# Two experts: every row through both, against rows sorted into nine blocks of one expert each

## What was changed

`experts` becomes two passes over the rows. `place_rows` projects, adds the residual, takes the statistics and scores each row, and gives each row a place in a scratch tensor of 9 x 512 slots: rows of expert 0 from the first slot upwards, rows of expert 1 from the last slot downwards. The counts come from one matmul against a triangle of ones and one against all ones. Each row goes to its slot with its mean, its 1/deviation and its row number (515 numbers) by an indirect DMA that GpSimd issues, 128 rows each; the 512 slots between the two kinds get empty rows by four more. `expert_blocks` then reads nine blocks of 512 slots; a block holds rows of one expert (and empty rows). The block's weights are blended on the chip from the two experts' weights by the block's 0/1 mask, ScalarE scaling one and VectorE adding the other; only the last block, which is always expert 1's and is taken first, uses them as they are. Both activations are computed for a block and blended likewise. Each tile's rows are sent to their places in the output by an indirect DMA by their row numbers; empty rows carry a number out of range and are dropped.

```diff
 
 TIE = -2.0 ** -25
+BLOCKS = SUPERS + 1
+SLOTS = BLOCKS * SUPER * P
+ROW, MEAN, RSTD, ROW_ID = MODEL + 3, MODEL, MODEL + 1, MODEL + 2
...
+def place_rows(nc, x2, mixed, proj, b_proj, w_router, slots, front_blocks):
...
+        @block.sync
+        def _(sp):
+            sp.dma_start(bias_raw[:], b_proj.rearrange("(a n) -> a n", a=1).to_broadcast([3, MODEL])).then_inc(bias_in, 16)
+            for s in range(SUPERS):
+                u = s % 2
+                cols = slice(s * SUPER * P, (s + 1) * SUPER * P)
+                if s >= 2:
+                    sp.wait_ge(projected, (s - 1) * SUPER)
+                sp.dma_start(mixed_t[u][:], mixed[:, cols].rearrange("(k p) q -> p k q", p=P)).then_inc(mixed_in[u], 16)
+                if s >= 4:
+                    sp.wait_ge(row_stored[s % 4], s // 4 * SUPER * 16)
+                sp.dma_start(rows_t[s % 4][:, :, 0:MODEL], x2[cols, :].rearrange("(r p) n -> p r n", p=P)).then_inc(x_in[s % 4], 16)
+                if s == 0:
+                    for e in range(EXPERTS):
+                        sp.dma_start(router[e][:], w_router[e:e + 1, :].to_broadcast([P, MODEL])).then_inc(small_in, 16)
+
...
+                u = s % 4
+                pool.wait_ge(placed, s + 1)
+                for r in range(SUPER):
+                    t = s * SUPER + r
+                    at = bass.IndirectOffsetOnAxis(ap=place_rows_t[:, t:t + 1], axis=0)
+                    pool.indirect_dma_start(slots, at, rows_t[u][:, r, :], None, bounds_check=SLOTS - 1,
+                                            oob_is_err=False).then_inc(row_stored[u], 16)
+            pool.wait_ge(placed, SUPERS + 1)
+            for r in range(SUPER):
+                at = bass.IndirectOffsetOnAxis(ap=spare_places[:, r:r + 1], axis=0)
+                pool.indirect_dma_start(slots, at, spare_row[:], None, bounds_check=SLOTS - 1,
+                                        oob_is_err=False).then_inc(spare_stored, 16)
+            for u in range(4):
+                pool.wait_ge(row_stored[u], SUPERS // 4 * SUPER * 16)
+            pool.wait_ge(spare_stored, SUPER * 16)
...
+        @block.tensor
+        def _(pe):
+            def project(s):
+                pe.wait_ge(mixed_in[s % 2], s // 2 * 16 + 16)
+                for r in range(SUPER):
+                    n = s * SUPER + r
+                    if n >= 2:
+                        pe.wait_ge(x_added, n - 1)
+                    bank = ps_x[n % 2]
+                    for k in range(KT):
+                        pe.matmul(bank[:], mixed_t[s % 2][:, k, r * P:(r + 1) * P], proj[:, k, :], start=(k == 0), stop=False)
+                    pe.matmul(bank[:], bias_ones[:], bias[:], start=False, stop=True).then_inc(projected, 1)
+                    if s >= 2 and r == 1:
+                        count(s - 2)
+
+            def count(s):
+                pe.wait_ge(masked, s + 1)
+                if s:
+                    pe.wait_ge(placed, s)
+                cols = slice(s * SUPER, (s + 1) * SUPER)
+                pe.matmul(ps_places[:], earlier[:], in_front[:, cols], start=True, stop=False)
+                pe.matmul(ps_places[:], every[:], counts[:, cols], start=False, stop=True).then_inc(counted, 1)
+
+            pe.wait_ge(bias_ready, 1)
+            pe.wait_ge(consts, 3)
+            for s in range(SUPERS):
+                project(s)
+            for s in (SUPERS - 2, SUPERS - 1):
+                count(s)
+            pe.wait_ge(placed, SUPERS)
+            pe.matmul(ps_places[:, 0:1], every[:], counts[:, TILES:TILES + 1], start=True, stop=True).then_inc(counted, 1)
+
+        @block.scalar
+        def _(act):
+            for s in range(SUPERS):
+                act.wait_ge(var_ready, s + 1)
+                act.activation(std[:], var_eps[:], ACT.Sqrt).then_inc(std_ready, 1)
+                for r in range(SUPER):
+                    act.activation(centred[:, r, :], rows_t[s % 4][:, r, 0:MODEL], ACT.Identity, bias=minus_mean[:, r:r + 1])
+                act.drain()
+                if s:
+                    act.wait_ge(scored_all, s)
+                act.wait_ge(std_ready, 2 * s + 2)
+                for r in range(SUPER):
+                    act.activation(normed[:, r, :], centred[:, r, :], ACT.Copy,
+                                   scale=rows_t[s % 4][:, r, RSTD:RSTD + 1]).then_inc(normed_ready, 1)
+
+        @block.vector
+        def _(dve):
+            def add(s):
+                rows = rows_t[s % 4]
+                dve.wait_ge(x_in[s % 4], s // 4 * 16 + 16)
+                for r in range(SUPER):
+                    row = rows[:, r, 0:MODEL]
+                    dve.wait_ge(projected, s * SUPER + r + 1)
+                    dve.tensor_tensor(row, row, ps_x[r % 2][:], ALU.add).then_inc(x_added, 1)
+                    dve.drain()
+                    dve.bn_stats(stats[:, r, :], row)
+                    dve.drain()
+                    dve.bn_aggr(rows[:, r, MEAN:MEAN + 2], stats[:, r, :])
+                dve.drain()
+                if s:
+                    dve.wait_ge(normed_ready, s * SUPER)
+                dve.tensor_scalar(minus_mean[:].rearrange("p (r a) -> p r a", a=1), rows[:, :, MEAN:MEAN + 1], -1.0, None, ALU.mult)
+                dve.tensor_copy(rows[:, :, ROW_ID:ROW_ID + 1].bitcast(I32),
+                                row_ids[:, s * SUPER:(s + 1) * SUPER].rearrange("p (r a) -> p r a", a=1))
+                dve.tensor_scalar(var_eps[:].rearrange("p (r a) -> p r a", a=1), rows[:, :, RSTD:RSTD + 1], LN_EPS, None, ALU.add)
+                dve.drain().then_inc(var_ready, 1)
+
+            def invert(s):
+                dve.wait_ge(std_ready, 2 * s + 1)
+                dve.reciprocal(rows_t[s % 4][:, :, RSTD:RSTD + 1], std[:].rearrange("p (r a) -> p r a", a=1)).then_inc(std_ready, 1)
+
+            def choose(s):
+                cols = slice(s * SUPER, (s + 1) * SUPER)
+                for r in range(SUPER):
+                    dve.wait_ge(normed_ready, s * SUPER + r + 1)
+                    dve.drain()
+                    for e in range(EXPERTS):
+                        dve.tensor_tensor_reduce(scored[e][:], normed[:, r, :], router[e][:], 1.0, 0.0, ALU.mult, ALU.add,
+                                                 score[e][:, r:r + 1])
+                dve.drain().then_inc(scored_all, 1)
+                dve.tensor_tensor(gap[:], score[0][:], score[1][:], ALU.subtract)
+                dve.drain()
+                dve.tensor_scalar(in_front[:, cols], gap[:], TIE, None, ALU.is_ge)
+                for r in range(SUPER):
+                    t = s * SUPER + r
+                    dve.drain()
+                    dve.tensor_tensor(counts[:, t + 1:t + 2], counts[:, t:t + 1], in_front[:, t:t + 1], ALU.add)
+                dve.drain().then_inc(masked, 1)
+
+            def place(s):
+                cols = slice(s * SUPER, (s + 1) * SUPER)
+                dve.tensor_scalar(behind[:], in_front[:, cols], -1.0, 1.0, ALU.mult, ALU.add)
+                dve.drain()
+                dve.tensor_tensor(behind[:], behind[:], from_back[:, cols], ALU.mult)
+                dve.drain()
+                dve.wait_ge(counted, s + 1)
+                dve.tensor_tensor(places[:], behind[:], ps_places[:], ALU.add)
+                dve.drain()
+                dve.tensor_copy(place_rows_t[:, cols], places[:])
+                dve.drain().then_inc(placed, 1)
+
+            dve.wait_ge(consts, 3)
+            dve.tensor_copy(row_ids[:], iotas[0][:])
+            dve.tensor_copy(from_back[:], iotas[0][:])
+            dve.tensor_copy(spare_from[:], iotas[1][:])
+            dve.tensor_copy(block_starts[:], iotas[2][:])
+            dve.memset(spare_row[:, ROW_ID:ROW_ID + 1].bitcast(I32), NO_ROW)
+            dve.drain()
+            dve.tensor_scalar(from_back[:], from_back[:], -1.0, float(SLOTS - 1), ALU.mult, ALU.add)
+            dve.wait_ge(bias_in, 16)
+            split_bias(dve, bias_raw, bias_parts, bias, ident).then_inc(bias_ready, 1)
+            add(0)
+            invert(0)
+            dve.wait_ge(small_in, EXPERTS * 16)
+            for s in range(1, SUPERS):
+                add(s)
+                choose(s - 1)
+                invert(s)
+                if s >= 2:
+                    place(s - 2)
+            choose(SUPERS - 1)
+            place(SUPERS - 2)
+            place(SUPERS - 1)
+            dve.wait_ge(counted, SUPERS + 1)
+            dve.tensor_scalar(places[:], spare_from[:], ps_places[:, 0:1], None, ALU.add)
+            dve.tensor_scalar(front_blocks[:], block_starts[:], ps_places[:, 0:1], None, ALU.is_lt)
+            dve.drain()
+            dve.tensor_copy(spare_places[:], places[:])
+            dve.drain().then_inc(placed, 1)
...
+def expert_blocks(nc, slots, front_blocks, a_t, b_t, bias_a, b_b, ident, out):
...
+        block_a = sb("f_block_a", [P, KT, FF])
+        block_b = sb("f_block_b", [P, FF_BLOCKS, MODEL])
+        bias_b = [sb(f"f_bias_b{e}", [P, MODEL]) for e in range(EXPERTS)]
```

(270 more changed lines are left out.)

156 lines of the change are left out of this document (68 added, 88 removed).

## What the kernel has to compute

```python
    # end of _L1_xattn_ref
    return out @ Wp + bp
    ...
def _L1_ffn_ref(x, Wg, W0a, b0a, W0b, b0b, W1a, b1a, W1b, b1b):
    scores = softmax(einsum('bsh,eh->bse', x, Wg), axis=-1)
    top_expert = argmax(scores, axis=-1)
    h0 = gelu(einsum('bsh,fh->bsf', x, W0a) + b0a, approximate=False)
    out0 = einsum('bsf,hf->bsh', h0, W0b) + b0b
    h1 = relu(einsum('bsh,fh->bsf', x, W1a) + b1a)
    out1 = einsum('bsf,hf->bsh', h1, W1b) + b1b
    mask0 = (top_expert == 0)[..., None]
    return out0 * mask0 + out1 * (1.0 - mask0)
    ...
    x = x + _L1_xattn_ref(_layernorm(x), ctx_2048, ...)
    x = x + _L1_ffn_ref(_layernorm(x), Wg, W0a, b0a, W0b, b0b, W1a, b1a, W1b, b1b)
```

## The kernel as it stood

| | before |
|---|---|
| median of 3 runs | 6456.6 us |
| profiled execution | 6448.81 us |
| its span in the trace | 6447.1 us |
| TensorE busy | 5805.9 us (90%) |
| VectorE busy | 4025.4 us (62%) |
| ScalarE busy | 3680.9 us (57%) |
| GpSimd busy | 1052.1 us (16%) |
| TensorE clock granted, mean | 0.954 of full speed |
| first load of the groups' data, in the trace | at 5358.94 us |

### One profiled run, no edit

One profiled execution on the slowest core, in us unless ns is written; L12 is line 12 of the kernel. 1 busy time (PEld: TensorE's weight loads), 2 busy tenths in 40 slices (PEclk: granted clock), 3 DMA queues, 4 the chain that ended last, 5 costly groups with the idle time before them and its releaser, 6 DMA issues. The chain is left out here.

```text
span 6447.1 us, 98965 instructions
## 1 busy us (share of the span) xinstructions
PE 5805.9 (90%) x27490; PEld 2165.4 (34%) x27490; DVE 4025.4 (62%) x11026; ACT 3680.9 (57%) x5075; POOL 1052.1 (16%) x1046
## 2 busy tenths in 40 slices
PE   8995978597779999999999999999999987999999
PEld 5552334242322222222222222222222223444444
DVE  6773341244778888888888888888888863122211
ACT  2221031011169999999899989998999981011110
POOL 6771000012512021202110211111011100000000
PEclk9997999798999999999999999999999998999999
DMA  3332101422320111011011101110111002000000
GB/s 99 98 102 93 38 18 59 148 59 66 81 43 22 25 27 20 22 26 28 17 26 26 25 19 24 27 24 19 25 27 23 22 13 106 20 31 22 26 7 13
DMA packets 327969, 260.16 MB, mean 40 GB/s; under 512 B 224502, under 2 KB 241174, under 8 KB 327336
## 3 DMA queue, kind: packets, MB, share of 16 engines
q1 hardware_dynamic: 327464, 254.19, 15.8%
HBM read 159.12 MB, written 52.02 MB: 33 GB/s over the span
## 5 line engine op out<-in xcount | busy, mean ns | idle before, releaser
L2025 ACT ACTIVATE x_expd<-x_ps_s,x_k_step_h 128x1024 f32<-128x1024 f32 x2048 | 2280.7, 1116 | 21.7 <-PE x_ps_s L1963 11.0
L2098 DVE TENSOR_SCALAR x_levels<-x_expd 128x1024 bf16<-128x1024 f32 x2048 | 1519.4, 743 | 40.8 <-ACT x_expd L2025 32.0
L2086 DVE CUSTOM_DVE_ANT_0 x_larger<-x_ps_side,x_gaps 128x512 bf16<-128x512 f32 x2008 | 1386.0, 690 | 68.0 <-PE x_ps_side L1944 47.4
L2037 ACT ACTIVATE x_gaps<-x_ps_side 128x512 f32<-128x512 f32 x2008 | 1194.4, 595 | 179.0 <-PE x_ps_side L1932 154.5
L1963 PE MATMUL x_ps_s<-x_q_aug,x_k_aug 102*128 102x512 bf16 x4096 | 1089.3, 386 | 54.7 <-ACT x_expd L2025 53.3
L1981 PE MATMUL x_ps_d<-x_expd,x_ones 128*32 128x512 f32 x8208 | 1095.6, 611 | 0.0
L1944 PE MATMUL x_ps_side<-x_k_peak,x_q_peak 96*128 96x512 bf16 x2008 | 797.1, 397 | 86.3 <-DVE x_part_peak L2086 80.7
L1932 PE MATMUL x_ps_side<-x_k_peak,x_q_peak 96*128 96x512 bf16 x2008 | 779.2, 388 | 82.5 <-issue 57.1
L1944 PEld LDWEIGHTS x_ps_side<-x_k_peak,x_q_peak 96*128 96x128 bf16 x2008 | 193.9, 97 | 1309.1 <-DVE x_part_peak L2086 1226.3
L1963 PEld LDWEIGHTS x_ps_s<-x_q_aug,x_k_aug 102*128 102x128 bf16 x4096 | 393.3, 99 | 601.0 <-ACT x_expd L2025 276.7
L2393 ACT ACTIVATE f_inner<-f_ps_a,f_bias_a 128x512 f32<-128x512 f32 x128 | 88.0, 687 | 668.6 <-PE f_ps_a L2343 668.5
(11 more groups left out here) (309 smaller groups left out, 5269.7 us busy)
## 6 DMA issues: line engine op xcount, KB each, us to landing
a_x<-in_x SPq DMA_DIRECT2D x64, 256.0 KB, 3.8
x_q_peak<-qT SPq DMA_DIRECT2D x32, 384.0 KB
x_k_aug<-kT SPq DMA_DIRECT2D x32, 384.0 KB
x_exp_sum<-inverses SPq DMA_DIRECT2D x33, 256.0 KB
a_c<-in_ctx SPq DMA_DIRECT2D x32, 256.0 KB, 4.0
a_graw<-kernel_padded SPq DMA_DIRECT2D x32, 256.0 KB, 4.0
base<-a_x SPq DMA_DIRECT2D x32, 256.0 KB, 2.9
hidden<-a_hid SPq DMA_DIRECT2D x32, 256.0 KB, 2.9
```

The source lines that it names most:

```text
L2025: act.activation(expd[n % RING][:], ps_s[n % 2][:], ACT.Exp, bias=LN_P_LEVELS, scale=k_step_h[:, kt:kt + 1]).then_inc(exp_ready, 1)
L2037: act.activation(gaps[g % 2][:], bank, ACT.Abs).then_inc(gap_used, 1)
L2086: dve.tensor_tensor_reduce(larger[g % 2][:], bank, gaps[g % 2][:], 0.5, LOWEST, ALU.add, ALU.max, part_peak[:, tile, pair:pair + 1]).then_ ...
L2098: dve.tensor_scalar(levels[n % LEVEL_RING][:], expd[n % RING][:], ROUNDER, ROUNDER, ALU.add, ALU.subtract).then_inc(rounded, 1)
```

## Timing with the edit

Run time went down by 4.9%.

The changed kernel takes 6138.91 us (median of 4 runs, 6134.6 to 6142.01), against 6453.13 us for the kernel before, timed beside it (4 runs). The ratio is 0.9513, 95% interval 0.9499 to 0.9528: 314 us less.

The account below looks back on a forecast made before the run. TensorE was taken to bound the last stage, at 1088 us. Blocks 562 us, placing pass 195 us and barrier 5 us sum to 762 us, a gain of 326 us: 6130 us, range 6070 to 6220.

Parts of the forecast that it names:

- The blocks: Nine blocks of experts: 60 us each, 540 us, plus some 22 us for first load, first transposes and last scatter: 562 us.
- an estimated 5 us between them: Between `up` and `down` of each block: VectorE blends the last inner block before normalising the rows TensorE must transpose.
- the blending of weights would hide: In the blocks: 24 VectorE passes blending weights, the last after `down`, should hide under `up` and `down`.
- The placing pass: Projection as a pass of its own, no longer hidden: 195 us, with 5 us for the extra barrier.
- the barrier: Extra wait between placing pass and blocks: 5 us.
- the last placing and scatters: At the end of the placing pass: 20 us.
- the forecast 160: All groups of the placing pass at 20 us per group: 160 us in all.
- The period of a group: In the placing pass: an estimated 20 us per group, as two of four projections wait within the adds.
- two projection banks: In the placing pass: with two banks TensorE can run only two tiles ahead, so two of four projections wait.
- VectorE's own work in a group: In the placing pass: eight scoring passes, four adds, as many statistics and small operations, about 17 us per group.
- Scatters: Indirect DMAs, shown in no earlier trace: assumed under 4 us each, hidden behind 20 us per group.
- The way to slower that the prediction named: 72 scatters at 14 us each on GpSimd bind the passes at 504 us each, about 6460 us; slower had chance 0.05.

## Looking back

### Why the prediction was right, and where it was not

**The main cause: TensorE set the stage, and the change takes half of the experts' matmuls from it.** Before, TensorE was busy for 1024.8 of the stage's 1090.5 us. A kernel that ran one expert for every row and left the other out, with no sorting at all, took 6017.41 us in its one run, and its stage was 440.3 us shorter than before. That is what halving is worth. The change gains 314.7 us in the stage, since sorting gives 125.6 us back. About 61 us of it are the ninth block (27.5 us each for its `up` and `down` matmuls, and the gap between them). The other 64 us are left by subtraction, and no run takes them apart: projecting and scoring, which stood between the matmuls of the groups before, became the placing pass of 210.3 us in which no expert runs.

The stage was forecast at 762 us and took 775.8 us: 3.5 us more in the blocks and 10.3 us more in the placing pass.

**The blocks were forecast at 562 us and took 565.5 us.** `up` and `down` take 27.48 and 27.47 us. The forecast had an estimated 5 us between them in each of nine blocks, because the transposes of the next rows wait until VectorE has normalised them, which it does only after its last blend. The gap measured 4.1 us in the first block, which blends nothing, and 5.2 to 6.4 us in the next seven, while the last has none: 47 us for the forecast 45. With the normalisation moved ahead of the blend it was 3.1 us, so the reason was right. The longer gaps go with a lower granted clock: the 16 transposes took 2.24 us at a granted clock of 1.00 in the gap of 5.2 us (5676.1 to 5681.3 us), and 3.71 us at 0.73 in one of 6.4 us (5797.5 to 5803.9 us). TensorE had stood for 2.7 us ahead of both, so why the clock fell in one and not in the other stays open. That the blending of weights would hide was right too: each `up` starts when the `down` before it ends. The forecast counted 24 VectorE passes for it; they are 16 in a block, counting the four of 1024 columns twice, beside the eight that blend activations.

**The placing pass was forecast at 200 us with the barrier (the wait for all scatters ahead of the blocks), and took 210.3 us; its end is the mis-sized term.** The forecast had 20 us for the last placing and scatters and 5 us for the barrier. From the end of the last group of adds, about 5535.6 us, to the first load of slots at 5574.46 us it took 39 us. Some 33 us of them were the scoring of the last two groups (each about 7 us, one after the other), their counting and placing, and then twelve scatters in a row, 15 us; 6 us passed until the next pass began. Part of the excess was made up for by the adds and scoring before it, which took 156.5 us (5379.1 to 5535.6 us) for the forecast 160.

**The period of a group was estimated at 20 us and was 21.5 on average, by a mechanism of which the prediction had one half.** It held the two projection banks to be what keeps TensorE to two tiles ahead of VectorE, so that two of a group's four adds wait, and two did. But with four banks alone a group still took 21.2 us. The counting matmuls stand behind the second tile of a projection and wait for VectorE to end its group; with these moved behind the fourth tile as well, a group took 16.2 us and the placing pass 181.5 us, and with them moved but two banks kept the pass took 210.9 us. Two limits of the same length lay on each other. That the forecast 160 us came so near is in part luck: a longer period was set off by the first group, which scores nothing and took 15.8 us, and by scoring that fell into the end of the pass. VectorE's own work in a group, forecast at about 17 us, took 15.7 us without its waits.

**Scatters (indirect DMAs of 128 rows) were assumed under 4 us and hidden; they are, except at the ends of the passes.** GpSimd issues one every 1.28 us, four in a group. With each sent twice the stage grew by 21.2 us, nearly all of it behind the last adds and behind the last `down`, and 68 x 1.28 = 87 us would have been the price on the path. The way to slower that the prediction named, scatters of 14 us each, would by its own numbers have bound the placing pass alone: 36 x 14 = 504 us is less than the 562 us of the blocks. The Trainium skill, in "DMA: Bandwidth & Descriptors", Anatomy of one DMA — SWDGE (gpsimd) path, gives about 2.0 us and the bytes at 436 GB/s for a transfer issued from GpSimd: an estimate of 2.6 us for 128 rows of 2060 bytes. The trace has 3.0 us, median, from issue to landing, so it agrees roughly.

### What to carry to other kernels

When matmuls are taken from a stage that TensorE bounds, first price the stage with those matmuls simply left out: what the real change gains less is the price of making them unnecessary, here 126 of 440 us. About 61 us of that are the added block; the rest, by subtraction, is work that no longer runs between the experts' matmuls. When an engine is held to a fixed distance ahead of another, look for every wait in its program that gives this distance: the second limit shows only when the first has gone, and removing one of two equal ones changed next to nothing here (1.5 us less and 1.8 us more, against 28.7 us less for both). The order of two short steps on a feeding engine can be worth more than its busy time suggests: moving the normalisation ahead of the last blends gave 23.6 us without any work less.

### What the runs showed of the hardware

A short stand of TensorE can cost more than itself. After a wait of 2.8 us in the placing pass the next projection took 5.24 us, where the one behind it took 3.70 us; the granted clock was 0.70 in the first (5459.2 to 5464.4 us), a mean of the levels 1.2 and 2.4 GHz, and 1.00, the level of 2.4 GHz, in the second (5464.7 to 5468.4 us). Without those waits (four banks, counting matmuls last) the granted clock was 1.00 through a whole group. But the length of the stand alone does not decide. TensorE stood for 2.7 us ahead of the transposes in seven of the gaps between `up` and `down`; the clock stayed at 1.00 in the first of them and was 0.73 to 0.76 in the other six. The rows (window, length, TensorE's busy time and instructions, granted clock, the DMA engines' busy share, GB/s), first of two such gaps, then of the two projections:

```profile
5676.10:5681.30 5.20, 2.24 (x17) 1.00 0.00 0
5797.50:5803.90 6.40, 3.71 (x18) 0.73 0.00 0
...
5459.20:5464.40 5.20, 5.17 (x8) 0.70 0.40 152
5464.70:5468.40 3.70, 3.70 (x10) 1.00 0.44 100
```

The Trainium skill, in "TensorE: Matmul & The Clock Gate", Part 1: The HAM clock gate, says that idleness brings the half rate and activity takes it off again. The traces agree in direction, though a stand of 2.7 us did not bring the lower clock each time.

An indirect DMA of 128 rows costs GpSimd about 0.98 us and another 0.30 us before the next one, whether it writes 515 numbers of each row (to the slots) or 512 (to the output); with each scatter sent twice, over twenty in a row, the pace stayed 1.28 us.
